# Normalising the first half of each batch on ScalarE instead of VectorE, in a GNN and mixture-of-experts kernel

## The edit

In steps with u = 1 the normalisation of half 0 of the previous batch is no longer four VectorE instructions `(x - mean) * rstd`, but four ScalarE activations `Identity(rstd * x + shift)` with shift = -mean * rstd per token. GpSimd makes the shift in two operations behind the reciprocal deviation. Half 1 and the last batch stay as they were.

```diff
             rstdb = [sb(f"rstdb{h}", [P, HK]) for h in range(2)]
+            shiftb = sb("shiftb", [P, HK])
...
# GpSimd
                 def deviations(b, h):
                     n = 2 * b + h
                     inverse_deviation(pool, mvb[h], rstdb[h], res_stats, n + 1, rstd_step, n + 1, rstd_done)
+                    if h == 0 and b < LAST_B:
+                        pool.wait_ge(rstd_done, n + 1)
+                        nc.gpsimd.tensor_tensor(shiftb[:], mvb[0][:, :, 0], rstdb[0][:], ALU.mult).then_inc(shift_done, 1)
+                        pool.wait_ge(shift_done, 2 * b + 1)
+                        nc.gpsimd.tensor_scalar(shiftb[:], shiftb[:], -1.0, None, ALU.mult).then_inc(shift_done, 1)
...
# ScalarE
+                def apply_norm(b):
+                    target = half_res(b, 0)
+                    act.wait_ge(shift_done, 2 * b + 2)
+                    for k in range(HK):
+                        ins = nc.scalar.activation(target[:, k, :], target[:, k, :], ACT.Identity, scale=rstdb[0][:, k:k + 1], bias=shiftb[:, k:k + 1])
+                    ins.then_inc(out_normed, 1)
+
                 def step(b, u):
                     if not (b == LAST_B and u + 2 >= UNITS):
                         activate(*ahead(b, u, 2))
+                    if u == 1 and b > 0:
+                        apply_norm(b - 1)
...
# VectorE
                     if u == 2 and b > 0:
                         add_residual(b - 1, 1)
-                    if u == 1 and b > 0:
-                        apply_norm(b - 1, 0)
                     if u == 5 and b > 0 and not last:
                         apply_norm(b - 1, 1)
```

More of the change, by code:

```diff
@@ L1129, in build_gnn_ffn @@
                 sem(n) for n in ("y_mm", "y_copied", "yt_done", "res_added", "res_step", "res_stats"))
-            out_step, rstd_step, rstd_done, out_normed = (sem(n) for n in ("out_step", "rstd_step", "rstd_done", "out_normed"))
+            out_step, rstd_step, rstd_done, out_normed, shift_done = (sem(n) for n in ("out_step", "rstd_step", "rstd_done", "out_normed", "shift_done"))
             last_out = sem("last_out")
```

## The computation

```python
def _layer_norm(x, gamma, beta):
    mu = jnp.mean(x, axis=-1, keepdims=True)
    var = jnp.var(x, axis=-1, keepdims=True)
    return (x - mu) * jax.lax.rsqrt(var + LN_EPS) * gamma + beta
...
top_w, top_i = jax.lax.top_k(rw_tok, K)             # K = 2 of 8 experts, the same for a whole batch
top_w = jax.nn.softmax(top_w, axis=-1)
h = jax.nn.gelu(jnp.einsum('nd,edf->enf', xf, W1) + b1[:, None, :], approximate=False)
y = jnp.einsum('enf,efd->end', h, W2) + b2[:, None, :]
out = jnp.einsum('ne,end->nd', w_dense, y).reshape(B, S, D)
out = _layer_norm(out + x, gamma, beta)
...
x = x + _L0_gnn_ref(_layernorm(x, axis=-1), ...)
x = x + _L0_ffn_ref(_layernorm(x, axis=-1), ...)
```

## Baseline

| | us |
|---|---|
| median of three timed runs (lowest to highest) | 848.54 (848.48 to 848.9) |
| the profiled execution's own time | 848.31 |
| its span | 846.7 |
| TensorE busy | 796.1 (94%) |
| VectorE busy | 664.4 (78%) |
| ScalarE busy | 459.2 (54%) |
| GpSimd busy | 278.9 (33%) |

### Its profile

The page is one execution under the profiler, slowest core; times in us unless marked ns, Lnnn a source line. Parts: engine busy times, 40 slices in busy tenths (PEclk is TensorE's granted clock), DMA queues, the critical chain, the costliest instruction groups (busy, mean ns, idle before and its releaser), DMA issues. The chain is left out here.

```text
span 846.7 us, 12236 instructions
## 1 busy us (share of the span) xinstructions
PE 796.1 (94%) x3707; PEld 648.6 (77%) x3707; DVE 664.4 (78%) x1378; ACT 459.2 (54%) x706; POOL 278.9 (33%) x282
## 2 busy tenths in 40 slices
PE   5999999999999999999999999999999997999983
PEld 3777888888778888887788888888888875777762
DVE  6878776778987767789877677878776685899996
ACT  3735444576344445763444458645554343898982
POOL 2454000007773000077730000772000014376776
PEclk9999999999999999999999999999999995999997
DMA  9761223212632132125322321234323003356422
GB/s 298 266 206 69 94 71 108 99 39 69 186 118 93 68 111 87 49 68 186 118 93 68 111 79 57 60 114 149 131 99 93 19 1 118 108 161 187 125 87 63
DMA packets 61519, 91.57 MB, mean 108 GB/s; under 512 B 4578, under 2 KB 38066, under 8 KB 61490
## 3 DMA queue, kind: packets, MB, share of 16 engines
q1 hardware_dynamic: 56578, 76.51, 27.8%
q0 software_dynamic: 4032, 14.68, 5.6%
q10 hardware_dynamic: 880, 0.04, 0.1%
HBM read 74.57 MB, written 16.65 MB: 108 GB/s over the span
## 5 line engine op out<-in xcount | busy, mean ns | idle before, releaser
L466 PE MATMUL ps_agg<-a_mat,nat_hi 128*128 128x512 f32 x608 | 238.1, 392 | 1.7 <-DVE nat_lo L911 1.7
L466 PE MATMUL ps_agg<-a_mat,nat_lo 128*128 128x512 f32 x608 | 236.7, 389 | 0.0
L466 PEld LDWEIGHTS ps_agg<-a_mat,nat_hi 128*128 128x128 f32 x608 | 114.1, 188 | 26.1 <-DVE nat_lo L911 2.5
L466 PEld LDWEIGHTS ps_agg<-a_mat,nat_lo 128*128 128x128 f32 x608 | 114.2, 188 | 23.5
L724 ACT ACTIVATE hT_hi<-hT 128x512 fp32r<-128x512 f32 x62 | 39.2, 632 | 141.5 <-DVE hT L942 141.5
L126 POOL TENSOR_SCALAR rstd<-mv 128x8 f32<-128x8 f32 x12 | 4.9, 405 | 335.9 <-DVE mv L110 334.9
L900 DVE SCALAR_TENSOR_TENSOR cand<-ps_hn,bias_hh,cand 128x512 f32<-128x512 f32 x78 | 58.5, 749 | 70.1 <-ACT cand L691 69.9
L707 ACT ACTIVATE cand<-cand,bias_ih 128x512 f32<-128x512 f32 x78 | 56.6, 725 | 92.9 <-DVE cand L903 92.9
L691 ACT ACTIVATE cand<-ps_r,bias_rz 128x512 f32<-128x512 f32 x78 | 53.6, 688 | 78.8 <-PE ps_r L484 78.2
L952 DVE TENSOR_TENSOR hT_lo<-hT,hT_hi 128x512 fp32r<-128x512 f32 x62 | 47.5, 766 | 39.5 <-ACT hT_hi L724 39.5
L484 PE MATMUL ps_in<-agg_hi,w_cur 128*128 128x512 f32 x160 | 69.5, 435 | 0.0
(11 more groups left out here) (243 smaller groups left out, 1790.4 us busy)
## 6 DMA issues: line engine op xcount, KB each, us to landing
a_raw<-in_adj_dram SPq DMA_DIRECT2D x50, 512.0 KB, 3.4
w_cur<-wc_dram SPq DMA_DIRECT2D x38, 384.0 KB, 3.7
w_sel<-w_split_dram SPq DMA_DIRECT2D x32, 256.0 KB, 3.4
a_next<-in_adj_dram SPq DMA_DIRECT2D x8, 512.0 KB, 8.4
xbuf<-in_x_dram POOLq DMA_DIRECT2D x8, 512.0 KB, 5.2
w_split_dram<-a_next POOLq DMA_DIRECT2D x8, 512.0 KB, 3.7
out_dram<-res SPq DMA_DIRECT2D x16, 256.0 KB, 2.3
xn<-in_x_dram SPq DMA_DIRECT2D x7, 512.0 KB, 5.3
```

Of the source, the lines that this page charges most:

```text
L466: mm = nc.tensor.matmul(ps_agg[h][:], part[lane][:, k, :], a_mat[lane][:, k, half(h)], start=(k == 0 and part is nat_hi), stop=(k == KB - ...
```

## Timing with the edit

Run time went up by 1.5%.

The changed kernel takes 862.34 us (median of four runs, 860.96 to 862.64) against 848.72 us of the kernel before in the same comparison: 1.015 times as long, with a 95% interval of 1.0135 to 1.0165.

A forecast was written before the change was run, and what follows sets the result against it. VectorE was taken as the bound before, ScalarE after: 0.3 us of work over the period plus 0.6 us of wait, 0.9 us per batch, 5.4 us in six batches, gives 854.0 us, range 849.5 to 860.0 us.

The forecast's parts named there:

- VectorE is the bound before and not after: Expert stage: VectorE sets the 14.54 us batch; losing four normalisations, 2.08 us, leaves it about 12.5 us, no longer the bound.
- ScalarE's own work: Per batch on ScalarE: about 13.2 us plus 1.65 us for four activations, 14.9 us, 0.3 more than the old period.
- the step on the wait: ScalarE at the normalisation: stands 1.3 us for the bias in the old timing, relieved VectorE takes back half, 0.6 us stays.
- the last batch counted as nothing: Seventh normalisation, in the last batch: ScalarE has less to do there, so nothing was counted for it.
- The bound forecast for the other side: ScalarE's instructions overlap, bias in time: 14.2 us per batch, six batches save 2 us, 846.5 us; chance of faster 0.10.

## Looking back

### Why the prediction was right in its direction and wrong in its size

**The main cause.** The move put a result of the chain VectorE, GpSimd in front of the gelus in ScalarE's in-order queue, one step before it can be ready. ScalarE stands 2.0 us for the bias at five of the seven normalisations and 0.3 us at the first and the last, the gelus behind it start later, VectorE waits for them (23.0 us in the stage, none before), and VectorE's next statistics, from which the next bias is made, are late in turn: a closed cycle. The batch went from 14.54 to 16.46 us. With the same work one step later in ScalarE's order the kernel took 850.57 us, 1.0007 of before; with the work in its place but its scale and bias taken from columns that were ready long ago it took 850.28 us, 0.9999 of before. With the wait alone, and VectorE normalising as before, it took 857.02 us, 1.0084 of before. So the moved work alone costs nothing that can be measured, the wait alone 7.1 us, and both together 13.6 us. The 7.1 us cannot be taken as a share of the 13.6: with the wait alone VectorE stayed full (15.38 of 15.80 us per batch), and 1.15 of the 1.26 us added per batch were one low part that had come to run beside GpSimd's work. VectorE's idling is not the cost by itself either: it also waited 11.5 and 9.6 us for ScalarE in the two kernels that lost nothing.

| normalisation of half 0 on | ScalarE waits for the bias | ratio to before (95%) |
|---|---|---|
| VectorE | yes | 1.0084 (1.0067 to 1.01) |
| ScalarE, constants | no | 0.9999 (0.9989 to 1.0009) |
| ScalarE, one step later | ready when it comes | 1.0007 (0.9997 to 1.0016) |
| ScalarE, as changed | yes | 1.015 (1.0135 to 1.0165) |

**Right: VectorE is the bound before and not after.** Its busy time per batch went from 14.16 to 12.26 us; 12.5 was forecast, as the period of 14.54 us less the 2.08 us of the four normalisations (from the busy time it would have been 12.1).

**Nearly right: ScalarE's own work.** The prediction took 13.2 us plus 1.65 us, 14.9 us per batch, as what ScalarE needs. Where nothing on ScalarE waits for the bias, a batch takes 14.47 us (scale and bias from constant columns, ScalarE alone on the chain) or 14.49 us (normalisation one step later). The four activations did cost 1.65 us, but ScalarE's busy time rose only from 13.18 to about 14.2 us: back to back its instructions overlap, a gelu beginning 0.63 us after a rounding that lasts 0.72. In a batch of before ScalarE often waited between them, and its busy time counted their ends in full; without waits the old work takes 12.5 us (14.15 less 1.65). The term was 0.4 us too high, so of the 0.3 us that it was to cost nothing was left: 14.5 us is the 14.54 us of before.

**Wrong: the step on the wait.** The prediction read from the trace of before that ScalarE would stand 1.3 us, and then let a relieved VectorE take back half of it, so that 0.6 us stayed. Nothing was taken back; the wait is 2.0 us, and the batch is 1.9 us longer where 0.9 was forecast. Of the 0.7 us by which the wait is above the 1.3, 0.4 are that ScalarE comes to the normalisation earlier relative to GpSimd's first operation on the variance (its last rounding ends 0.75 us after that begins, at 784.64, and not 1.17 us as before), and 0.3 that the way from there to the bias takes 2.79 us and not the 2.5 us counted. The relief of VectorE was real, but it lies in the part of the batch in which VectorE now waits for ScalarE. The part that leads to the bias begins only when ScalarE delivers a rounded activation, and then VectorE has a low part, the normalisation of half 1, another low part and the residual addition in front of the statistics, in this order. Before, VectorE's backlog hid how late ScalarE delivered; after, VectorE starts the moment ScalarE delivers, and no earlier start is to be had. An engine that was the bound and becomes a waiting one does not run ahead of the one that it waits for. The period must then be summed around the cycle, 8.1 us of ScalarE, 5.4 of VectorE and 3.0 of GpSimd: 16.5 us. The wait of 2.0 us is what this sum leaves over ScalarE's 14.4 us, and not a quantity of its own.

The cycle was tested by its length: with one more small GpSimd power on the way to the bias the kernel took 870.95 us. This way became 0.88 us longer (3.67 instead of 2.79 us), and the batch became 0.89 us longer (17.35 instead of 16.46 us), while GpSimd was busy only 10.71 us of the 17.35.

**Wrong: the last batch counted as nothing.** From the normalisation in the second batch to that in the last one 98.56 us pass instead of 87.26 (737.29 to 835.85 us, and 737.24 to 824.50): the six batches give 11.3 us. The spans differ by 13.6 us, so the end gives 2.3 us more. Of these 1.0 us lie between that normalisation and the next residual addition (3.69 instead of 2.68 us), where ScalarE's normalisation again stands in front of a gelu, and 1.2 us between this and the last residual addition (8.67 instead of 7.51 us). In that second stretch the windows of the changed kernel show TensorE at the lower of its two clocks:

```profile
840.00:842.00 2.00, 0.70 (x3) 0.22 (x2) 1.81 (x10) 1.97 (x5) 0.14 (x1) 1.00 0.00 0
842.00:844.00 2.00, 1.65 (x8) 1.37 (x8) 1.52 (x3) 1.37 (x3) 1.92 (x3) 0.75 0.01 4
844.00:846.00 2.00, 2.00 (x7) 1.61 (x6) 1.75 (x6) 0.00 (x0) 1.33 (x1) 0.50 0.00 0
```

TensorE is busy 0.70 of 2 us, and then the granted clock is 0.75 and 0.50, 1.2 GHz, while its last matmuls are on the chain of the end, most of them with 0.43 us where one at 842.85 takes 0.23. How much of the 1.2 us is the clock and how much the late arrival was not taken apart.

**The bound forecast for the other side did not come.** The prediction's way to a faster kernel was a ScalarE that needs only 14.2 us and a bias in time. The two kernels in which ScalarE did not wait for the bias needed 14.5 us per batch and came out level with the kernel before: VectorE's 14.54 us per batch were traded for 14.5 us of a ScalarE that is as full as VectorE was.

The Trainium skill, in "Perfetto Trace Analysis", section "Optimizing Scalar/DVE Operations", says that when VectorE is saturated it may make sense to offload work to ScalarE. This trace had VectorE saturated, at 14.16 of 14.54 us, and no run here gained by it: ScalarE stood at 13.18 us and took 1.65, so even without the wait for the bias a batch took 14.5 us.

### What to carry to other kernels

Before work is moved off the engine that sets the pace, follow what the moved instruction waits for, and see whether the way to it leads back to the engine that now has to wait: if it does, sum the cycle from start to start, with every instruction that stands in order between, and compare that sum with the period. Do not count on the relieved engine to shorten a wait that was read off the old trace: here the wait was 1.3 us by the old trace and 2.0 us in the new one, since the backlog of the old bound had hidden how late its inputs came. Put the moved instruction where its operand is already there; the same work one step later made the kernel 1.0007 times as long here, within its interval nothing, instead of 1.015.

### What the runs showed of the hardware

VectorE and GpSimd lengthen each other, and this decides what some links of the cycle cost. In the changed kernel, start and length in us:

```profile
794.60 1.27 POOL L1254 TENSOR_TENSOR res<-res,x_res 128x512 f32<-128x512 f32 x1
...
794.76 1.66 DVE L1435 SCALAR_TENSOR_TENSOR g_lo<-act_out,top_w_all,g_hi 128x512 fp32r<-128x512 f32 x1 [0.37 <-ACT g_hi L1388]
...
797.37 0.74 DVE L1435 SCALAR_TENSOR_TENSOR g_lo<-act_out,top_w_all,g_hi 128x512 fp32r<-128x512 f32 x1
```

The same instruction takes 1.66 us when it begins during GpSimd's addition and 0.74 us otherwise: it ends 0.55 us after GpSimd does, at 795.87. The former stands on the cycle, so about 0.9 of the 16.46 us are this collision. The four normalisations on VectorE show it as well: in the kernel before they took 2.08 us when they began during GpSimd's addition (787.80, the addition from 787.43 to 789.03) and 1.11 us otherwise (781.51). It works the other way too. Two pairs of rows of the kernel before:

```profile
778.30 1.04 POOL L120 TENSOR_TENSOR rstdb<-rstdb,neg_half 128x4 f32<-128x4 f32 x1
778.49 3.10 DVE L1420 SCALAR_TENSOR_TENSOR g_lo<-act_out,top_w_all,g_hi 128x512 fp32r<-128x512 f32 x3
...
785.82 2.07 DVE L1420 SCALAR_TENSOR_TENSOR g_lo<-act_out,top_w_all,g_hi 128x512 fp32r<-128x512 f32 x3
785.83 1.62 POOL L120 TENSOR_TENSOR rstdb<-rstdb,neg_half 128x4 f32<-128x4 f32 x1
```

Where GpSimd's power is well ahead it takes 1.04 us, and the three low parts 3.10, of which a part lies beside GpSimd's next addition (from 779.31); where the low parts are recorded 0.01 us ahead they take 2.07 us and the power 1.62. With starts so close the record does not tell who is held up: with the wait alone a low part that is recorded 0.05 us ahead of GpSimd's multiplication (802.89 and 802.94) was the one that took longer, 1.89 us. Removing a collision from the cycle was not tried.

The Trainium skill, in "SBUF — State Buffer", section "SBUF: two separate sides", says that a VectorE operation with two SBUF inputs and a GpSimd operation that reads SBUF exclude each other, the second being blocked for the whole of the first. This trace agrees for the low part, which reads two tiles of SBUF: 1.66 us against 0.74, its end 0.55 us behind that of GpSimd's addition.
